# Second layer of a graph network: one wait for both halves of a round's gathered rows

## The chip, the core and the metric

The program runs on one core of a Trainium2 chip. The metric is the device time of one execution in microseconds (us). Below, PE is TensorE (the matmul engine), PEld its weight loads, DVE is VectorE, ACT is ScalarE, POOL is GpSimd and SP is SyncE. POOL issues the indirect DMAs that gather rows by an index; SP issues the plain loads and stores.

## The reference

A graph has 3125 nodes with 256 features and 50000 edges, sorted by destination. Two layers follow each other, each with a residual and a layer norm:

```
x = layernorm(x + layer0(x, ...))     # typed attention over the edges
x = layernorm(x + layer1(x, ...))     # the layer of this change
# layer1: relation r = edge_type_16, weight W[16, 256, 256], gate g[16, 256]
msg  = (x @ W[r])[src] * edge_weight * sigmoid(x @ g[r])[src]
agg  = segment_sum(msg, dst, n_nodes)
out1 = relu(agg)
```

Layer 1 is computed as a table of all gated messages, one row of 256 numbers for each pair of node and relation. Each edge then picks its row of that table, the row is multiplied by the edge's weight, and the rows are summed by destination.

## The kernel before

Destinations are cut into 26 rounds of 121 nodes (`ROUNDS`). A round owns up to 2048 edges, laid out as 128 partitions by 16 columns (`U`). While layer 0 runs, TensorE also makes the messages of layer 1 for the nodes that are ready, and SP stores them into a table in HBM (`message_table`). When all are stored, the second layer's own stage begins; it is the subject here, and rounds are counted from 0 below.

In that stage each engine runs its own program over the rounds, and semaphores tie them together. There are four buffers for the gathered rows and four for the weighted one-hot matrices (`LB` = 4; buffer `q` serves every fourth round).

- POOL, `gather_messages` (L646 to L655): before it fills a buffer again it waits until TensorE has summed the round that used it, that is the gather of round k waits for the sum of round k-4 (`l_agg`, L649). Then it issues 16 indirect DMAs (L651), each of 128 rows of 1 KB. The first eight raise one semaphore when they land, the last eight another: `l_landed[q][0]` and `l_landed[q][1]`.
- TensorE, `l1` (L947 to L956): waits that DVE has read the PSUM bank's last sum (`l_z`), that the one-hot matrices are there (`l_oh`), and for the first half of the rows; does eight matmuls; waits for the second half; does eight more. All 16 add into one PSUM bank of 121 by 256 (L954). Operands are fp32, and the profile shows two records (a weight load and a matmul, twice) for each of the 16, so 32 matmul records a round. The last matmul raises `l_agg`.
- DVE: `weigh_onehot` (L1518) makes the 16 one-hot matrices of the round two ahead, then `finish` (L1498) takes the sum out of PSUM with the relu and the residual (L1504), and does the layer norm. ACT gives the square root (L1176).
- SP loads the residual rows (L516) and stores the result (L522).

The order of each engine's work is the order of its program; `turns` (L128) runs rounds 0 to 5 as straight code, rounds 6 to 21 in a loop of four rounds a pass, and rounds 22 to 25 as straight code again.

Of the kernel before, what the change touches and what calls it, by code (L numbers as in the profile page):

```python
# [20 lines left out]
U = 16  # L21
# [131 lines left out]
def build(nc, x, nt_rows, rec, dst_lines, norm, dst_grid, Wk, Wq, Wv, Ratt, Rmsg, pri, Wa, skip, Wr, gate_w, out):  # L153
# [11 lines left out]
    with ctx:  # L165
# [6 lines left out]
        def sems(name, n):  # L172
            return [sem(f"{name}{k}") for k in range(n)]
# [165 lines left out]
        l_landed = [sems(f"l_landed{q}_", 2) for q in range(LB)]  # L339
# [344 lines left out]
        def _(pe):  # L684
# [262 lines left out]
            def l1(r):  # L947
                if r.refills:
                    pe.wait_ge(l_z, r.again)
                pe.wait_ge(l_oh, r.done)  # L950
                for u in range(U):
                    if u % (U // 2) == 0:
                        pe.wait_ge(l_landed[r.q][u * 2 // U], r.used)
                    last = mm(b_l[r.q][:NODES, 0:C], onehot_w[:, r.q, u, :], mrows[:, r.q, u, :],  # L954
                              start=(u == 0), stop=(u == U - 1))
                last.then_inc(l_agg, 1)  # L956
            pe.wait_ge(qe_used[1], ROUNDS * QB)
            turns(pe, l1)


# [719 lines left out]
```

## Time and profile before

| what | value |
|---|---|
| three runs | 1801.48, 1804.83, 1800.02 us; median 1801.48 |
| profiled execution, first to last instruction (span) | 1798.2 us |
| median less that span | 3.3 us |
| second layer's stage: first message gather to the end of the span | 1179.28 to 1798.2 us |
| PE busy over the span | 1322.6 us (74%) |
| PE records of L954 | 832, 276.1 us busy |
| POOL message gathers (L651) | 416, 395.7 us busy |
| mean TensorE clock granted over the span | 0.848 of full |

The profiled execution's own time is not listed apart from the three runs; its span is what the sums below are made on, and 3.3 us are added to compare with the median. A timeline row reads: start in us from the span's start, duration in us, engine, line, operation, output and inputs, shapes, how many instructions were merged, and in brackets how long the engine sat idle before and what ended that. "issue" there means that the engine waited for nothing that the profile shows; "remote" means a semaphore that another engine raised. A stretch row gives for each engine its busy time and number of instructions, then the granted TensorE clock as a share of full speed, the share of the DMA engines and GB/s.

### The profile page before, as it was taken

To read this page: it belongs to the slowest core of one execution; us is meant where nothing else is said; L and a number is where in the kernel's file an instruction comes from. 1 tells how busy PE (TensorE), PEld (TensorE's weight loads), DVE (VectorE), ACT (ScalarE), POOL (GpSimd) and SP (SyncE) were. 2 spreads that over 40 slices of the span, in tenths; PEclk is the share of its full clock that TensorE was granted. 3 is DMA by queue.
4 is the path that set the end of the run, shared out by engine and by line. 5 is a ranking of instruction groups with operands and counts; after the bars stand their busy time and mean duration, and the time that the engine had idled before them with its cause. 6 is when DMAs were issued, how large, how long until landed. Compare 5 with 4: busy or idle time off the path is not lost.

```text
span 1798.2 us, 21483 instructions
## 1 busy us (share of the span) xinstructions
PE 1322.6 (74%) x6758; PEld 1088.5 (61%) x6758; DVE 921.7 (51%) x1914; ACT 492.7 (27%) x1069; POOL 890.4 (50%) x905
## 2 busy tenths in 40 slices
PE   5799999458999999999999999943424444444444
PEld 4788888447878787878787888732313323332333
DVE  5744444468777777787878787221212222222222
ACT  3222222304454545454444444500000000000000
POOL 1041000476565656565656563057576666666661
PEclk9899999769999999999999999965556666666666
DMA  7454446566676767776767675333333333333331
GB/s 143 130 152 145 135 133 225 151 191 181 209 238 210 238 208 232 217 238 207 238 211 238 209 239 161 106 111 110 87 110 99 105 102 103 104 103 103 104 102 44
DMA packets 103851, 286.56 MB, mean 159 GB/s; under 512 B 20805, under 2 KB 40409, under 8 KB 100661
## 3 DMA queue, kind: packets, MB, share of 16 engines
q0 software_dynamic: 56032, 169.34, 31.5%
q1 hardware_dynamic: 47774, 116.71, 21.3%
q8 instruction: 19, 0.31, 0.1%
q14 instruction: 26, 0.20, 0.0%
HBM read 189.33 MB, written 96.65 MB: 159 GB/s over the span
## 4 chain that ended last, share of the span: by engine, by line
PE 56%; issue 24%; DVE 7%; DMA 6%; POOL 3%; ACT 1%; SPq 1%; another core or an unknown queue 1%; DVEq 0%; ACTq 0%; POOLq 0%
PE bank L954 14%; PE bank L837 11%; PE bank L865 10%; PE bank L795 5%; PE bank L729 5%; DMA kv_table<-tstage 4%; PE bank L783 2%; POOL kv L651 2%; PE bank L813 2%; PE bank L751 2%; PE bank L737 1%; DVE kv L1367 1%; PE bank L757 1%; POOL kv L637 1%; DVE S L1372 1%
## 5 line engine op out<-in xcount | busy, mean ns | idle before, releaser
L637 POOL DMA_INDIRECT kv<-kv_table,rows x416 | 458.6, 1102 | 304.9 <-PE bank L865 130.9
L651 POOL DMA_INDIRECT kv<-message_table,rows x416 | 395.7, 951 | 264.7 <-issue 123.5
L954 PE MATMUL bank<-kv,onehot_w 128*121 128x256 f32 x832 | 276.1, 463 | 336.7 <-issue 300.8
L954 PEld LDWEIGHTS bank<-kv,onehot_w 128*121 128x121 f32 x832 | 186.6, 226 | 426.2 <-issue 389.8
L837 PE MATMUL bank<-wr_r,x1T_r 128*121 128x512 f32 x1248 | 324.8, 403 | 2.2 <-ACT mstage L1098 2.2
L837 PEld LDWEIGHTS bank<-wr_r,x1T_r 128*121 128x121 f32 x1248 | 217.7, 183 | 51.9 <-ACT mstage L1098 3.3
L1504 DVE SCALAR_TENSOR_TENSOR z<-bank,xb 121x256 f32<-121x256 f32 x26 | 10.9, 420 | 429.7 <-remote 280.1
L1098 ACT ACTIVATE mstage<-bank,gate 121x256 f32<-121x256 f32 x416 | 171.0, 470 | 149.9 <-PE bank L837 137.3
L865 PE MATMUL bank<-kv,onehot_r 128*121 128x264 f32 x832 | 202.4, 392 | 0.0
L1176 ACT ACTIVATE sd<-mv,eps 121x1 f32<-121x1 f32 x26 | 7.7, 295 | 604.5 <-DVE mv L1510 513.4
L865 PEld LDWEIGHTS bank<-kv,onehot_r 128*121 128x121 f32 x832 | 150.3, 186 | 29.0
L1367 DVE TENSOR_TENSOR kv<-kv,bank 128x512 f32<-128x512 f32 x208 | 131.7, 674 | 47.4 <-PE bank L795 35.5
L795 PE MATMUL bank<-qb_r,onehotT_r 121*128 121x256 f32 x832 | 130.3, 301 | 14.6 <-DVE kv L1367 11.8
L1372 DVE TENSOR_REDUCE S<-kv 128x32 f32<-128x1024 f32 x104 | 127.1, 1222 | 10.7
L795 PEld LDWEIGHTS bank<-qb_r,onehotT_r 121*128 121x128 f32 x832 | 115.3, 199 | 19.8 <-issue 14.1
L1458 DVE TENSOR_TENSOR kv<-kv 128x1024 f32<-128x1024 f32 x104 | 120.4, 1220 | 12.8 <-ACT kv L1108 10.3
L1524 DVE TENSOR_SCALAR onehot_w<-iota_n,dstl,norms 128x121 f32<-128x121 f32 x416 | 111.1, 361 | 29.9 <-issue 18.5
L729 PE MATMUL bank<-xmT_r,w_r 128*128 128x484 f32 (+1 forms) x504 | 108.3, 377 | 10.5 <-DVE tstage L1299 8.4
L1056 ACT ACTIVATE onehotT_r<-bank 121x512 fp32r<-121x512 f32 x104 | 62.2, 598 | 178.0 <-PE bank L783 166.8
L729 PEld LDWEIGHTS bank<-xmT_r,w_r 128*128 128x128 f32 x504 | 91.8, 195 | 25.9 <-DVE tstage L1299 7.2
L751 PE MATMUL bank<-rel_r,kvT_r 128*121 128x384 f32 x312 | 65.1, 352 | 25.8 <-DVE kvT_r L1239 25.8
L783 PE MATMUL bank<-ident_r,onehot_r 128*121 128x128 f32 x416 | 71.3, 296 | 16.6 <-DVE onehot_r L1359 10.8
(135 smaller groups left out, 1397.7 us busy)
## 6 DMA issues: line engine op xcount, KB each, us to landing
message_table<-mstage SPq DMA_DIRECT2D x104, 484.0 KB
kv_table<-tstage SPq DMA_DIRECT2D x26, 1210.0 KB
kv<-kv_table,rows POOLq DMA_INDIRECT x416
kv<-message_table,rows POOLq DMA_INDIRECT x416
query_table<-qstage_r SPq DMA_DIRECT2D x26, 242.0 KB
qb_r<-query_table SPq DMA_DIRECT2D x26, 242.0 KB
kv<-in_Wr POOLq DMA_DIRECT2D x2, 2048.0 KB, 14.6
xb<-in_x SPq DMA_DIRECT2D x26, 121.0 KB
```

The costliest lines, as they stand in the source:

```text
L637: pool.indirect_dma_start(kv[:, n % 2, u, 0:2 * C], None, ktab, bass.IndirectOffsetOnAxis(ap=rows[:, 0, n, u:u + 1], axis=0)).then_inc(kv_ ...
L651: pool.indirect_dma_start(mrows[:, r.q, u, :], None, mtab, bass.IndirectOffsetOnAxis(ap=rows[:, 1, r.number, u:u + 1], axis=0)).then_inc(l ...
L729: last = mm(b[:, 0:plan.width], lhsT, rhs, start=(n == 0), stop=(n == len(terms) - 1))
L795: last = mm(b_qe[pr % 2][:, q * C:(q + 1) * C], onehotT_r[:, 2 * pr + q, :], qb_r[:, r.par, part, :], start=(part == 0), stop=(part == 1))
L837: last = mm(b_m[c % 2][:NODES, :], x1T_r[:, f.par, a, h, :], wr_r[:, w, h, 2 * c:2 * c + 2, :], start=(n == 0), stop=(n == len(terms) - 1))
L865: last = mm(b_agg[:NODES, 0:C + H], onehot_r[:, r.par, u, :].bitcast(F32), kv[:, r.par, u, C:ROW], start=(u == 0), stop=(u == U - 1))
L954: last = mm(b_l[r.q][:NODES, 0:C], onehot_w[:, r.q, u, :], mrows[:, r.q, u, :], start=(u == 0), stop=(u == U - 1))
L1098: last = a(mstage[:, b % 2, q % (RT // PARTS), :], b_m[c % 2][:NODES, k * C:(k + 1) * C], ACT.Copy, scale=gate[:NODES, f.par, q:q + 1])
L1367: ins = v.tensor_tensor(k, k, b_qe[pr % 2][:, :].rearrange("p (a c) -> p a c", a=2), ALU.mult)
L1372: v.tensor_reduce(S[:, :, u:u + 4].rearrange("p h u -> p u h"), kv[:, r.par, u:u + 4, 0:C].rearrange("p u (h d) -> p u h d", h=H), AX.X, A ...
L1458: v.tensor_tensor(w, w, e, ALU.mult).then_inc(weighted[g], 1)
L1524: last = v.tensor_scalar(onehot_w[:, r.q, u, :], iota_n[:, :], dstl[:, j, u], norms[:, j, u], ALU.is_equal, ALU.mult)
```

## The change

TensorE's wait for the second half of the rows is moved from the ninth matmul of a round to the first. Nothing else is changed: same gathers, same buffers, same matmuls in the same order.

```
                 pe.wait_ge(l_oh, r.done)
+                for half in range(2):
+                    pe.wait_ge(l_landed[r.q][half], r.used)
                 for u in range(U):
-                    if u % (U // 2) == 0:
-                        pe.wait_ge(l_landed[r.q][u * 2 // U], r.used)
                     last = mm(b_l[r.q][:NODES, 0:C], onehot_w[:, r.q, u, :], mrows[:, r.q, u, :],
                               start=(u == 0), stop=(u == U - 1))
                 last.then_inc(l_agg, 1)
```

On TensorE, at the start of the stage (rounds 0 and 1, which use buffers 2 and 3; `l_landed2_0` is the first half of buffer 2), the program's rows change as follows:

```order
-L954 MATMUL bank<-kv,onehot_w 121x256 [waits l_landed2_0,l_oh,qe_used1]
-L954 MATMUL bank<-kv,onehot_w 121x256 x7
-L954 MATMUL bank<-kv,onehot_w 121x256 [waits l_landed2_1]
-L954 MATMUL bank<-kv,onehot_w 121x256 x7
-L954 MATMUL bank<-kv,onehot_w 121x256 [waits l_landed3_0,l_oh]
-L954 MATMUL bank<-kv,onehot_w 121x256 x7
+L954 MATMUL bank<-kv,onehot_w 121x256 [waits l_landed2_0,l_landed2_1,l_oh,qe_used1]
+L954 MATMUL bank<-kv,onehot_w 121x256 x15
+L954 MATMUL bank<-kv,onehot_w 121x256 [waits l_landed3_1,l_landed3_0,l_oh]
+L954 MATMUL bank<-kv,onehot_w 121x256 x15
```

The matmuls stand where they stood; the second half's wait moved ahead of the first of them, so a round's 16 matmuls stand behind one set of waits. The programs of the other four engines are the same.

## Rows read from the trace of the kernel before

**Rows 1.** Costliest groups, second layer: line, operation, count, busy us, mean ns, idle before

```profile
L651 POOL DMA_INDIRECT kv<-message_table,rows x416 | 395.7, 951 | 264.7 <-issue 123.5
L954 PE MATMUL bank<-kv,onehot_w 128*121 128x256 f32 x832 | 276.1, 463 | 336.7 <-issue 300.8
```

**Rows 2.** Waits of POOL in the second layer: total us, times, longest

```profile
POOL kv L651 <- remote: 64.0, 10, 12.3
```

**Rows 3.** Timeline of POOL: first gather, then gathers around its stops, and the last

```profile
1179.28 1.00 POOL L651 DMA_INDIRECT kv<-message_table,rows  x1 [77.22 <-DMA message_table<-mstage]
...
1278.33 0.95 POOL L651 DMA_INDIRECT kv<-message_table,rows  x1 [0.30 <-issue]
1291.62 0.94 POOL L651 DMA_INDIRECT kv<-message_table,rows  x1 [12.35 <-remote]
...
1331.96 0.95 POOL L651 DMA_INDIRECT kv<-message_table,rows  x1 [0.30 <-issue]
...
1350.89 0.95 POOL L651 DMA_INDIRECT kv<-message_table,rows  x1 [0.30 <-issue]
1359.57 0.95 POOL L651 DMA_INDIRECT kv<-message_table,rows  x1 [7.72 <-remote]
...
1398.55 0.94 POOL L651 DMA_INDIRECT kv<-message_table,rows  x1 [0.30 <-issue]
1404.94 0.94 POOL L651 DMA_INDIRECT kv<-message_table,rows  x1 [5.45 <-remote]
...
1722.37 0.95 POOL L651 DMA_INDIRECT kv<-message_table,rows  x1 [5.51 <-remote]
...
1761.46 0.94 POOL L651 DMA_INDIRECT kv<-message_table,rows  x1 [0.31 <-issue]
```

**Rows 4.** Timeline of PE, start of the second layer

```profile
1190.98 6.29 PE L954 MATMUL bank<-kv,onehot_w 128*121 128x256 f32 x16 [19.12 <-DMA kv<-message_table,rows]
1200.89 6.47 PE L954 MATMUL bank<-kv,onehot_w 128*121 128x256 f32 x16 [3.61 <-DMA kv<-message_table,rows]
1211.09 6.48 PE L954 MATMUL bank<-kv,onehot_w 128*121 128x256 f32 x16 [3.73 <-DMA kv<-message_table,rows]
1220.92 6.69 PE L954 MATMUL bank<-kv,onehot_w 128*121 128x256 f32 x16 [3.36 <-DMA kv<-message_table,rows]
1231.45 0.76 PE L954 MATMUL bank<-kv,onehot_w 128*121 128x256 f32 x1 [3.83 <-DMA kv<-message_table,rows]
...
1291.33 8.98 PE L954 MATMUL bank<-kv,onehot_w 128*121 128x256 f32 x32 [0.62 <-issue]
```

**Rows 5.** Timeline of DVE and PE inside one run of gathers (1404.94 to 1444.75)

```profile
1418.49 0.34 DVE L1524 TENSOR_SCALAR onehot_w<-iota_n,dstl,norms 128x121 f32<-128x121 f32 x1 [1.05 <-issue]
...
1433.15 0.58 PE L954 MATMUL bank<-kv,onehot_w 128*121 128x256 f32 x1 [2.22 <-issue]
1435.95 0.58 PE L954 MATMUL bank<-kv,onehot_w 128*121 128x256 f32 x1 [2.22 <-issue]
...
1447.86 12.44 PE L954 MATMUL bank<-kv,onehot_w 128*121 128x256 f32 x45 [0.81 <-issue]
```

**Rows 6.** Timeline of DVE: it takes the sums of rounds 1, 3 and 9

```profile
1291.44 0.42 DVE L1504 SCALAR_TENSOR_TENSOR z<-bank,xb 121x256 f32<-121x256 f32 x1 [60.40 <-issue]
...
1330.50 0.42 DVE L1504 SCALAR_TENSOR_TENSOR z<-bank,xb 121x256 f32<-121x256 f32 x1 [26.77 <-issue]
...
1456.30 0.41 DVE L1504 SCALAR_TENSOR_TENSOR z<-bank,xb 121x256 f32<-121x256 f32 x1
```

**Rows 7.** Stretches: busy of PE, PEld, DVE, ACT, POOL (count), clock, DMA share, GB/s

```profile
1191.00:1231.00 40.00, 25.91 (x64) 18.90 (x64) 5.61 (x21) 0.29 (x1) 30.24 (x33) 0.67 0.38 112
1231.00:1279.00 48.00, 10.68 (x18) 5.26 (x19) 0.04 (x1) 0.00 (x0) 36.42 (x39) 0.50 0.36 105
```

**Rows 8.** Timeline of PE and DVE at the end of the span

```profile
1765.99 18.66 PE L954 MATMUL bank<-kv,onehot_w 128*121 128x256 f32 x76 [0.81 <-issue]
...
1784.75 0.42 DVE L1504 SCALAR_TENSOR_TENSOR z<-bank,xb 121x256 f32<-121x256 f32 x1 [4.77 <-PE bank L954]
...
1786.48 0.41 DVE L1515 TENSOR_SCALAR x<-z,mv,rstd 121x256 f32<-121x256 f32 x1
```

More of the change, by code:

```diff
@@ L950, in l1 @@
                 pe.wait_ge(l_oh, r.done)
+                for half in range(2):
+                    pe.wait_ge(l_landed[r.q][half], r.used)
                 for u in range(U):
-                    if u % (U // 2) == 0:
-                        pe.wait_ge(l_landed[r.q][u * 2 // U], r.used)
                     last = mm(b_l[r.q][:NODES, 0:C], onehot_w[:, r.q, u, :], mrows[:, r.q, u, :],
```

## The prediction

> **What bounds the kernel now.** The change touches only the second layer's stage, so I read the profile from there. The costliest groups [rows 1] show two engines that could set its pace: POOL with 416 gathers at a mean of 951 ns, and PE with 832 records, busy for 276.1 us but idle for 336.7 us before them. Of that idle time 300.8 us go to "issue": PE waited for nothing that the profile shows. A change to what PE waits for is therefore read with care: most of PE's idle time is not spent in the wait that is moved.
>
> POOL is the one that runs through. Its timeline [rows 3] steps at 1.25 us a gather (0.95 us and 0.30 us of issue), so a round of 16 takes 20.0 us. From the first gather at 1179.28 to the end of the last at 1762.40 are 583.1 us; its ten stops on other engines make 64.0 us of them [rows 2]. Gathers and these stops are the stage, and what follows the last gather is the tail, 1762.4 to 1798.2.
>
> What are the stops? POOL stops ahead of rounds 5, 8, 10, 12 and so on to 24, where it needs the sum of four rounds earlier. The first ends at 1291.62, just after DVE takes round 1's sum at 1291.44 [rows 3, 6]. What is odd is why the sum is so late: round 1's second half was landed when PE began on it at 1220.92, and its records end at 1227.6 [rows 4], yet DVE, idle for 60.40 us, gets the sum 64 us later [rows 6].
>
> The stretches show the reason's outline. While gathers run without a pause, PE's records thin out: 18 of them in the 48 us from 1231 to 1279, against 64 in the 40 us before [rows 7], and inside a later run of gathers one every 2.80 us with 2.22 us of issue before each [rows 5]. DVE's one-hot instructions, which wait for no data there, get gaps of 1.05 us too [rows 5]. A few us after the gathers pause, everything runs dense again: 32 records in 8.98 us from 1291.33 [rows 4], 45 in 12.44 us from 1447.86 [rows 5]. Something that the gathers load heavily slows PE's instructions and the handing over of its sums. I do not know what it is; the rows show its size. The stops grow with the run of gathers ahead of them: 12.35 us after 100.0 us of gathers, 7.72 after 60.2, 5.45 after 39.9 [rows 3]. That is 0.11 to 0.12 us of stop for each us of gathering, plus about 0.9 us a stop, whatever PE had reached by then. So the stage's length hangs on POOL's gathers, not on when PE begins a round.
>
> **The change part by part.** (a) *The wait moved in rounds 0 to 2.* Only at the start does PE wait for landings at all. It now takes halves as they land, at 1190.98, 1200.89, 1211.09, 1220.92 and 1231.45 [rows 4]. With one wait, round 0 begins at 1200.89 in place of 1190.98, 9.9 us later, and round 1 at 1220.92, 9.8 us later. It then runs 32 records without a pause, in 9 to 12.8 us (8.98 us as in [rows 4], or 6.29 + 6.47 us as now), so round 0 ends 2.5 to 6.3 us later than 1207.4, and round 1 by 1233.7 at the latest. Behind PE waits DVE, and then POOL, for round 1's sum; but POOL has 80 gathers to issue until 1279.28 in any case [rows 3], 45 us after that, and its stop of 12.35 us is on the line that the later stops fit. So the cover is POOL's gathering, and I take 0 us. If round 1's sum came late by the whole shift, the cost would be 9.9 us, and that is the upper bound. Below: the stop could shrink only if PE's late start took load off the gathers; even all of it is 12.35 us.
>
> (b) *The wait moved in rounds 3 to 25.* By then both halves have landed long before PE comes to the round. Round 9's gathers ended by 1399.5 [rows 3], and PE works on it until DVE takes its sum at 1456.30 [rows 6]; round 25's gathers end at 1762.40, and PE still has 76 records, more than two rounds, to do from 1765.99 on [rows 3, 8]. The moved wait is then met at once: 0 us in 23 rounds.
>
> (c) *The instructions that carry waits.* The second half's wait leaves a matmul in the middle of a round and joins up to three others ahead of the first one. Where one instruction cannot hold them all, PE gets about one more a round. No row shows its price. In a run of gathers one PE record and its weight load take 2.80 us [rows 5], so 1.4 us each is the upper bound, and 0 the lower; PE is not on POOL's path while the gathers run, so I take 0. If all ten stops grew by 1.4 us it would be 14 us.
>
> (d) *How stops fall.* Round 7's gathers begin at 1331.96 without a stop, and the sum that they need, round 3's, is taken at 1330.50 [rows 3, 6]: 1.5 us to spare. If the late start leaves PE a little behind, POOL stops there, after two rounds of gathers and not three. Stops would then be 12.35 + 10 x 5.5 = 67.4 us, 3.4 more than the 64.0 now. But only one round, not two, would follow the last stop: PE would have some 25 records fewer to do after the last gather (a round's 32 less the 7 that 20 us of gathers at 2.80 us would have let through), at 18.66/76 = 0.25 us each [rows 8] some 6 us, and the slow stretch there would be 2.3 us shorter. That nets about -5 us, with (a)'s few us on top some -3 us, 1798.5.
>
> The sum: 1798.2 + 0 (a) + 0 (b) + 0 (c) = 1798.2 us for the span, and 3.3 us on top as now: 1801.5, the median of the runs shown.
>
> **Two rules weighed.** The row: PE's first half of round 0 runs from 1190.98 to 1197.27 while the second half's gathers are in flight [rows 4]. The change gives this overlap up. The Trainium skill, DMA: Bandwidth & Descriptors, section "Rules for kernel authors", says to issue a DMA early, compute, and wait on its semaphore late, which speaks against the change. By that rule each round would lose its first half's matmuls, some 6.3 us in 26 rounds, 164 us and a total of 1965; by the rows it concerns rounds 0 to 2 alone.
>
> The other row is the granted clock, 0.67 of full from 1191 to 1231 (between the 1.2 and the 2.4 GHz level) and 0.50, the lower level, from 1231 to 1279 [rows 7]. That rule is a rival.
>
> **The rivals.** *Slower, the shift comes through:* round 1's sum decides when POOL goes on after round 4. If the slowing already holds when PE does rounds 0 and 1, round 1 is done late and POOL's first stop grows, up to 9.9 us: 1811.4. It decides from the point where PE still has round 1's matmuls to do when the gathers' load has cleared, at 1291. For it: PE does half of round 0 at full pace by 1197.3 now and would not. Against it: the dense pace after 1291 makes up 16 records in 4 us. *Slower, the added instructions:* 14 us by (c), 1815.5; against it, the stops of the later rounds keep to 5.4 to 5.5 us.
>
> *Faster, the clock:* one run of 32 records takes 8.98 us where two runs of 16 take 12.76 us [rows 4], as the clock stands higher in a long run. If that brought sums out earlier and shrank POOL's stops by a sixth to all of their 64.0 us, the time would be 1791 to 1737. The Trainium skill, TensorE: Matmul & The Clock Gate, section "HAM oscillation", recommends just this, to do the matmuls of a group together and not around DMA waits. Against it: only rounds 0 to 2 have such waits, and the stops follow the length of the gathers.
>
> *No effect because nothing there waits* is the forecast itself; the pairing of (d) is its variant.
>
> **How the numbers follow.** The three runs lie within 4.8 us, and about 0.3%, 5.4 us, can be told from no change. Chances: forecast 0.48; other pairing 0.24 (1793 to 1803, of it 0.04 below 1796); the shift comes through 0.13; added instructions 0.05; the clock or less load 0.10. So faster 0.14, same 0.68, slower 0.18. The range goes from 1794, the pairing's lower part, to 1812, the shift at its full price; it leaves out the clock rival and the added instructions, 0.15, and small ends of the rest.
>
> **What would show it.** PE's first record of the stage at about 1200.9, in one run of 32; POOL still at 1.25 us a gather; a first stop near 12 us, then stops of 5.4 to 5.5 us after every two rounds (or one of 7.7 first); PE thin inside the gathers as now. Wrong would be: a first stop of over 18 us, stops that no longer follow the length of the gathers, or PE dense inside them.

## The result and the profile after

The changed kernel took 1797.8 us (median; 1795.05 to 1801.88 over 12 runs) against 1801.99 us (1799.78 to 1805.81, 12 runs) of the kernel before on the same chip. The ratio is 0.9974, with a 95% interval of 0.9965 to 0.9983. That is a gain of 4.2 us, where no change was forecast. Two later comparisons, each beside its own runs of the kernel before, gave 0.9996 [0.9985, 1.0006] and 0.9987 [0.9977, 0.9997]: by the three intervals the gain lies between nothing and some 6 us, about what a measurement of this kernel can tell.

The profiled execution has a span of 1793.4 us. POOL first: its costliest group, which answers to [rows 1],

```profile
L651 POOL DMA_INDIRECT kv<-message_table,rows x416 | 394.8, 949 | 266.5 <-issue 122.8
```

and its waits for other engines in the second layer, which answer to [rows 2].

```profile
POOL kv L651 <- remote: 68.0, 12, 11.8
```

A gather takes as long as it did, and the stops have grown by 4.0 us. The next rows are POOL's timeline at its first three stops and the last gathers, which answer to [rows 3].

```profile
1259.54 0.94 POOL L651 DMA_INDIRECT kv<-message_table,rows  x1 [0.93 <-remote]
...
1291.19 0.94 POOL L651 DMA_INDIRECT kv<-message_table,rows  x1 [11.80 <-remote]
...
1330.22 0.94 POOL L651 DMA_INDIRECT kv<-message_table,rows  x1 [0.30 <-issue]
1336.52 0.95 POOL L651 DMA_INDIRECT kv<-message_table,rows  x1 [5.35 <-remote]
...
1381.90 0.95 POOL L651 DMA_INDIRECT kv<-message_table,rows  x1 [5.36 <-remote]
...
1744.58 0.94 POOL L651 DMA_INDIRECT kv<-message_table,rows  x1 [5.62 <-remote]
...
1763.46 0.95 POOL L651 DMA_INDIRECT kv<-message_table,rows  x1 [0.30 <-issue]
```

Count rounds at 20 us each. After 1291.19 come rounds 5 and 6, and POOL now stops ahead of round 7 at 1331.2, where it ran through before. From there it stops ahead of every odd round to 25: the last stop ends at 1744.58, and only round 25 is gathered after it. Before, the last stop ended at 1722.37, and rounds 24 and 25 followed it [rows 3]. From the first gather (1178.78) to the end of the last (1764.40) are 585.6 us in place of 583.1. What comes after is the other half of the sum, PE and DVE at the end, which answer to [rows 8].

```profile
1766.53 13.40 PE L954 MATMUL bank<-kv,onehot_w 128*121 128x256 f32 x47 [1.50 <-issue]
...
1780.03 0.42 DVE L1504 SCALAR_TENSOR_TENSOR z<-bank,xb 121x256 f32<-121x256 f32 x1 [4.77 <-PE bank L954]
...
1781.76 0.41 DVE L1515 TENSOR_SCALAR x<-z,mv,rstd 121x256 f32<-121x256 f32 x1
```

After the last gather PE has 47 records to do in one dense piece, where it had 76 [rows 8], and the tail from the last gather's end to the span's end is 29.0 us in place of 35.8. So +2.5 us in the gathers' stretch and -6.8 us in the tail: -4.3 us. (The stretch grew by less than the stops, as the gathers and the pauses between them took 1.6 us less.) (The span is 4.8 us shorter; the other half us is the first gather, which began that much earlier.) Now the start, which answers to [rows 4, 5].

```profile
1200.51 9.71 PE L954 MATMUL bank<-kv,onehot_w 128*121 128x256 f32 x32 [29.15 <-DMA kv<-message_table,rows]
1220.49 7.37 PE L954 MATMUL bank<-kv,onehot_w 128*121 128x256 f32 x20 [10.27 <-DMA kv<-message_table,rows]
...
1243.88 0.58 PE L954 MATMUL bank<-kv,onehot_w 128*121 128x256 f32 x1 [2.21 <-issue]
1246.68 0.58 PE L954 MATMUL bank<-kv,onehot_w 128*121 128x256 f32 x1 [2.21 <-issue]
...
1287.98 18.50 PE L954 MATMUL bank<-kv,onehot_w 128*121 128x256 f32 x66 [1.52 <-issue]
```

PE begins when round 0 is complete, does it in one run of 32, and gets through 20 of round 1's 32 records before it thins out to one per 2.80 us. The stretches, which answer to [rows 7], show how far behind that leaves it (busy time and count of PE, PEld, DVE, ACT, POOL, then clock, DMA share, GB/s).

```profile
1191.00:1231.00 40.00, 17.46 (x53) 13.20 (x53) 0.00 (x0) 0.00 (x0) 30.25 (x33) 0.65 0.37 105
1231.00:1279.00 48.00, 9.74 (x17) 4.63 (x17) 5.82 (x21) 0.29 (x1) 35.79 (x39) 0.52 0.37 108
...
1291.00:1331.00 40.00, 23.53 (x76) 15.87 (x76) 11.20 (x42) 0.59 (x2) 30.36 (x32) 0.71 0.40 113
```

70 records up to 1279, where there were 82. From 1279 to 1291 both kernels have 8; from 1291 to 1331 the kernel before has fewer than the 76 here:

```profile
1291.00:1331.00 40.00, 21.30 (x69) 14.97 (x69) 11.67 (x44) 0.59 (x2) 29.93 (x32) 0.67 0.39 111
```

That makes 154 by 1331 against 159 (a record that crosses a border counts twice; one by one they are 153 and 159). The sums that POOL needs, in DVE's timeline, answer to [rows 6].

```profile
1336.34 0.42 DVE L1504 SCALAR_TENSOR_TENSOR z<-bank,xb 121x256 f32<-121x256 f32 x1 [33.06 <-issue]
```

Round 3's sum is taken at 1336.34 and POOL goes on with round 7 at 1336.52. Before, the sum came at 1330.50, 1.5 us ahead of need [rows 3, 6]. Now it missed the moment, 1331.2, and came in the pause that this made.

### The profile page after: what moved, and what is told of

Its sections match the earlier page's. It is cut to its first block, busy times and chain, and to the rows that moved or that the text cites. A ratio compares the mean times of both kernels' runs of the same rounds, so it can differ in the third digit from the quotient of the medians.

```text
span 1793.4 us, 21502 instructions
## 1 busy us (share of the span) xinstructions
PE 1320.5 (74%) x6758; PEld 1086.3 (61%) x6758; DVE 922.8 (51%) x1914; ACT 493.5 (28%) x1069; POOL 888.6 (50%) x905
## 4 chain that ended last, share of the span: by engine, by line
PE 57%; issue 24%; DVE 7%; DMA 6%; POOL 3%; ACT 1%; SPq 1%; another core or an unknown queue 1%; DVEq 0%; ACTq 0%; POOLq 0%
PE bank L954 15%; PE bank L837 11%; PE bank L865 10%; PE bank L729 5%; PE bank L795 5%; DMA kv_table<-tstage 4%; PE bank L783 2%; PE bank L751 2%; PE bank L737 2%; POOL kv L651 2%; PE bank L813 1%; DVE kv L1367 1%; DVE S L1372 1%; POOL kv L637 1%; PE bank L757 1%
```

## The experiments

The theories had names in the expectations. **P**: the late start tips POOL's pairing of stops at round 7, and that alone gives the gain. **T**: the gain is in the tail, by how many rounds are gathered after POOL's last stop. **G**: the stops are made by the run of gathers, not by PE's work. **W**: whole rounds in one run help PE. Other letters (B, N, I, F, V) are explained in the expectations where they come up. All traces are of one execution of each kernel.

**One part of the change at a time, and the pairing forced.** Four kernels on one chip.

start_only, the new wait in rounds 0 to 2 alone (code shortened):

```
+  early = isinstance(r.i, int) and r.number < 3
+  if early:
+      for half in range(2): pe.wait_ge(l_landed[r.q][half], r.used)
-      if u % (U // 2) == 0:
+      if u % (U // 2) == 0 and not early:
```

> One wait for both halves in rounds 0 to 2 alone; rounds 3 to 25 wait half by half as before. Theory P (pairing): the change acts only through the late start, which makes POOL stop ahead of round 7 in place of round 8, so that one round of gathers and not two follows the last stop. It expects the changed kernel's time, 1797.8 us (1795 to 1800), stops ahead of rounds 5, 7, 9 ... 25, the last gather ending near 1764 and the last sum near 1780. Theory W (whole rounds: later rounds gain by one set of waits) expects the time of before, 1802 us, with the stops of before.

rest_only is the same with the test turned round: rounds 3 to 25 alone.

> One wait for both halves in rounds 3 to 25 alone; rounds 0 to 2 wait half by half as before. Theory P expects the time of before, 1802 us (1800 to 1804), with stops ahead of rounds 5, 8, 10 ... 24, as the first two sums come as early as before. Theory W expects the changed kernel's time, 1797.8 us.

before_stop7 is the kernel before, where POOL waits for one more sum ahead of round 7; after_stop6 is the changed kernel with one more ahead of round 6:

```
-  pool.wait_ge(l_agg, r.again)
+  pool.wait_ge(l_agg, r.again + (1 if r.number == 7 else 0))
```

> The kernel before, with TensorE waiting half by half everywhere; POOL waits ahead of round 7 for one sum more (round 4's and not only round 3's), so it stops there as in the changed kernel. Theory P expects that this alone gives the changed kernel's time, 1797.8 us (1795 to 1800), with two rounds of gathers between stops from round 5 on and one after the last stop. Theory W, and a theory that the late start itself helps, expect 1802 us or more, since a stop is added and TensorE is unchanged.

> The changed kernel, but POOL waits ahead of round 6 for one sum more (round 3's), so the later stops fall ahead of rounds 8, 10 ... 24 as in the kernel before. Theory P expects the changed kernel's gain to go: a stop of about 3 us after 20 us of gathers, then stops of 5.5 us, two rounds after the last stop, 1801 to 1804 us. Theory W expects the gain to stay but for that one stop: 1798 to 1801 us.

Measured: start_only 1802.22 us, ratio 0.9992 [0.9982, 1.0003]; rest_only 1802.94, 0.9998 [0.9984, 1.0013]; before_stop7 1803.87, 1.0003 [0.9994, 1.0013]; after_stop6 1800.43, 0.9986 [0.9975, 0.9997]. None has a gain as large as the change's first one, and P fails: start_only, rest_only and before_stop7 do stop ahead of round 7, yet come back to even rounds at 10. That rest_only stops there (for 5.41 us) speaks against P in a second way, as its PE starts as early as in the kernel before. POOL's timeline of start_only shows how:

```profile
1340.51 0.95 POOL L651 DMA_INDIRECT kv<-message_table,rows  x1 [5.38 <-remote]
...
1383.80 0.95 POOL L651 DMA_INDIRECT kv<-message_table,rows  x1 [3.23 <-remote]
...
1408.58 0.95 POOL L651 DMA_INDIRECT kv<-message_table,rows  x1 [5.01 <-remote]
```

After the stop ahead of round 7 that ahead of 9 is only 3.23 us; POOL stops again one round later, and from there ahead of 12, 14 and so on to 24. T fits the four traces: even pairing goes with the sum of before (see the table below). One ratio does not fit well: that of after_stop6 leaves out 1. Its trace is of the slowest of its 12 executions (1806.53 us), and whether the others stop ahead of the same rounds is not known. W falls with rest_only, which runs rounds 3 to 25 whole and gains nothing.

**The tail alone.** before_stop25 leaves PE as before and gives POOL a stop ahead of round 25 (the same edit, with 25 for 7). after_mid25 is the changed kernel with a stop in the middle of round 25's gathers, PE taking that round by halves; before_mid25 is the kernel before with the same stop:

```
   for u in range(U):
+      if r.number == ROUNDS - 1 and u == U // 2:
+          pool.wait_ge(l_agg, r.number - 1)
       pool.indirect_dma_start(mrows[:, r.q, u, :], None, mtab,
```

> The kernel before, TensorE waiting half by half everywhere; POOL waits ahead of round 25, the last, for one sum more (round 22's and not only round 21's), so one round follows its last stop. Theory T expects gathers and stops of 585.6 to 587 us, a tail of 27 to 30 us and a time 3 to 8 us below before (1795 to 1800), with no change on TensorE at all. Theory W (TensorE's longer runs are the gain) expects an added stop of about 3 us and 1804 to 1807 us.

> The changed kernel, but POOL waits between the two halves of the last round's gathers for the sum of round 23, and TensorE takes that last round half by half. Theory T, taken further: TensorE keeps its dense pace through shorter runs of gathers, so less is left after the last gather; gathers and stops 2 to 3 us longer, tail 24 to 26 us, 1 to 4 us below the changed kernel. If the tail is fixed by something else (the store of the result, say), it is 2 to 3 us slower than the changed kernel.

> The kernel before, TensorE half by half as it was, with one wait added for POOL: between the two halves of round 25's gathers it waits for the sum of round 23. Theory T (what stands on TensorE when POOL's last gather ends sets the tail; the rest of the stage goes by the gathers and their stops): the added stop gives one more pause in the last stretch; first gather to last gather end some 585 to 590 us in place of 583, tail some 19 to 23 us in place of 36, time 1789 to 1796, ratio 0.994 to 0.998, about as the changed kernel with the same stop, although TensorE's waits are not changed. Rival (the gain of the changed kernel with that stop rests on TensorE's whole rounds): this one gains nothing, 1799 to 1804.

Measured: before_stop25 1796.73 us, 0.9981 [0.9968, 0.9994]; after_mid25 1792.72, 0.9950 [0.9936, 0.9964]; before_mid25 1795.7, 0.9954 [0.9940, 0.9968]. A longer stretch of gathers (592.0, 589.6 and 592.0 us) is more than paid for by tails of 22.0, 19.1 and 19.5 us. T holds without the change: before_mid25, which stops ahead of even rounds to 24 like the kernel before, gains as much by the wait in the middle of round 25 as the changed kernel does. before_stop25 shows something else too. Up to round 24 it is the kernel before, yet its trace stops ahead of 5, 7, 9 and so on to 23: the odd pairing, without the change. So its gain is not that of the added wait alone, which made the stop ahead of 25 9.95 us long. PE's last rows in before_mid25:

```profile
1764.40 14.81 PE L956 MATMUL bank<-kv,onehot_w 128*121 128x256 f32 x62
1781.18 3.71 PE L956 MATMUL bank<-kv,onehot_w 128*121 128x256 f32 x16 [1.96 <-DMA kv<-message_table,rows]
```

The pause lets PE catch up, and only half a round is left when the last rows land. after_mid25 and before_mid25 are the fastest kernels here that compute the whole result (their intervals overlap); after_mid25 is faster than the kernel before and, with after_again measured beside it on the same chip, than the changed one.

**The size of the change's gain.** The changed kernel twice more:

> The changed kernel once more, beside the three that follow. Theory T (tail): it is faster only because one round of gathers, not two, follows POOL's last stop. It expects some 4 us less than the kernel before (ratio about 0.9975), with gathers and stops together taking about 585.6 us (2.5 more than before) and 29 us from the end of the last gather to the end of the span (7 less than before). If a trace shows two rounds after the last stop, T expects that run within 2 us of before.

> The changed kernel once more, to measure the size of its gain a third time (0.9974 and 0.9996 of the kernel before so far). Theory T: in the trace one round after POOL's last stop (stops ahead of rounds 5, 7, 9 and so on to 25), tail 29 to 30 us, first gather to last gather end 585 to 588 us, ratio 0.997 to 1.000. Rival (the pairing is by chance from run to run): stops ahead of even rounds, tail 36 us, ratio 1.000.

Measured: 1799.24 us, 0.9996, and 1800.91 us, 0.9987 (intervals above). Both traces have the odd pairing. The time from the first message gather to the span's end leaves out what the earlier stages vary by (that gather starts between 1177.9 and 1186.9 us in these traces). Worked out from the first gather, the last gather's end and the span:

| kernel | last stop ahead of | gathers' stretch | tail | sum, us |
|---|---|---|---|---|
| before | 24 | 583.1 | 35.8 | 618.9 |
| start_only | 24 | 583.2 | 35.9 | 619.1 |
| rest_only | 24 | 583.3 | 36.9 | 620.2 |
| before_stop7 | 24 | 583.1 | 35.8 | 618.8 |
| after_stop6 | 24 | 583.2 | 37.2 | 620.4 |
| changed kernel, three traces | 25 | 585.6, 587.9, 585.7 | 29.0, 29.9, 29.3 | 614.6, 617.8, 615.0 |
| before_stop25 | 25 | 592.0 | 22.0 | 613.9 |
| after_mid25 | mid 25 | 589.6 | 19.1 | 608.7 |
| before_mid25 | mid 25 | 592.0 | 19.5 | 611.5 |

Even pairing 618.8 to 620.4, odd pairing 614.6 to 617.8: with one trace each, the sign is plain and the size is 1 to 6 us. In after_again the gathers' stretch was 2 us longer; 1.6 us of it are longer stops (69.6 us in all), and why they were longer is not known.

**What makes the stops.** The step that failed rests on this. First, half_matmuls: the changed kernel without the second eight matmuls of each round (half of the edges left out). half_rows: each gather takes 512 bytes of a row (half of each row is left out, and the same indices name other rows). paced: POOL writes a 32 by 1 tile after each gather.

> The changed kernel without the matmuls of each round's second half (eight of 16 are left out; all rows are still gathered and waited for). Theory G (POOL's stops are made by the run of gathers): the stops stay, about 5.5 us after 40 us of gathers, and gathers and stops together stay at 583 to 586 us; the tail gets shorter by up to 9 us. Theory I (the stops are made by the number of TensorE's instructions): TensorE has half as many, so the stops fall to half or go, and the stage shortens by 30 to 60 us.

> The changed kernel; each gather moves 128 rows of 512 bytes in place of 1 KB (half of a row's columns are gathered, by the same indices, so from other rows; the matmuls are the same and read what stands in the buffer for the rest). Rival B (the gathers' bytes load what slows TensorE and DVE): stops of POOL fall to half or less, 2 to 3 us after 40 us of gathers, and first gather to last gather end to 550 to 560 us. Rival N (the number of gathers, or of their rows, does it): stops stay at 5 to 6 us, first gather to last gather end 583 to 590 us, time within 0.3% of the changed kernel. If the whole of the stops goes, first to last gather end is 520 us.

> The changed kernel; POOL writes a small tile of its own (32 partitions by 1) after each message gather, which puts a pause of some 0.1 us between gathers. Theory G (work that the run of gathers holds up is given back in the next pause, at about 0.115 us of pause for each us of gathers): pauses of 0.1 to 0.15 us a gather do the work of the stops; the stops of 5.5 us shrink to under 2 us, first gather to last gather end stays between 575 and 595 us, TensorE runs no more than a round behind the gathers, the tail falls to 18 to 25 us, time 1783 to 1795. Rival (the slowing ends only when the gathers have stopped for some us together): the stops stay at 5.5 us, and the pauses are added to them, 416 x 0.1 = 40 us or more: 1835 and above.

half_matmuls took 1787.98 us (two runs; 0.9923 [0.9903, 0.9943]), its gathers' stretch 583.4 us with 61.7 us of stops, in six pieces of up to 12.5 us: the stretch that G expects, but not its stops of 5.5 us. The time fell by the tail, 21.5 us. half_rows took 1800.91 us (0.9980 [0.9969, 0.9992]): 583.3 us, stops of 5.6 to 5.7 us from round 12 on. So bytes do not make the stops (B falls). It also fell back to stops ahead of even rounds, with a tail of 35.4 us, although PE's waits are those of the change.

paced took 1801.37 us (0.9984 [0.9972, 0.9996]). Its waits of POOL:

```profile
POOL kv L652 <- issue: 50.5, 294, 0.2
POOL pace L655 <- issue: 44.3, 70, 1.6
POOL kv L652 <- remote: 26.8, 10, 3.0
```

The stops fell from 68.0 to 26.8 us while the stretch stayed at 587.1 us: the pauses did take the place of the stops, as G said, and were not added to them. But stops of 2.4 to 3.0 us were left, ahead of even rounds to 24, and the tail was 34.1 us, not 18 to 25. That part of the expectation, and the time, missed.

Then the gathers' rows and the other engines' instructions. few_rows: gathers of 64 rows, PE sums over those 64 partitions (half of the edges left out). few_onehots: VectorE makes a round's 16 one-hot matrices by two instructions over all 16; few_half is few_onehots with the first eight matmuls alone (half of the edges left out). The edit of the one-hots, shortened:

```
-  for u in range(U):
-      last = v.tensor_scalar(onehot_w[:, r.q, u, :], iota_n[:, :], dstl[:, j, u], norms[:, j, u], ALU.is_equal, ALU.mult)
-  last.then_inc(l_oh, 1)
+  o = onehot_w[:, r.q, :, :]
+  d, w = (t[:, j, :].rearrange("p j u -> p (j u)").unsqueeze(2).broadcast_to([P, U, NODES]) for t in (dstl, norms))
+  v.tensor_tensor(o, iota_n[:, :].unsqueeze(1).broadcast_to([P, U, NODES]), d, ALU.is_equal).then_inc(l_hot, 1)
+  dve.wait_ge(l_hot, r.done)
+  v.tensor_tensor(o, o, w, ALU.mult).then_inc(l_oh, 1)
```

> The changed kernel; each gather takes rows for 64 of its 128 partitions, and TensorE sums over those 64 (the other half of the edges is left out); the number of gathers and of instructions stays. If the number of gathers makes the stops: POOL still at 1.25 us a gather, stops 5 to 6 us, first gather to last gather end 580 to 590 us. If the rows do: POOL at 0.7 to 1.0 us a gather, and stops of half the size or less by each us of gathering, first gather to last gather end 300 to 450 us; time 1500 to 1670.

> The changed kernel, with VectorE's 16 one-hot instructions of a round made by 2 (a compare and a product over all 16 columns, same numbers). Theory I (beside the gathers each engine begins only one instruction per 1.4 us once a stock of some tens is used up, and the stops refill it): TensorE still needs 64 a round (32 records and 32 weight loads), so it sets the sums as before; stops stay at 5 to 6 us, first gather to last gather end 580 to 588 us, ratio to the kernel before 0.995 to 1.001. Rival V (VectorE's instructions set the stops): stops under 3 us, first to last gather end under 560 us, time under 1780 us.

> The same, and TensorE does only the first eight matmuls of each round (the other eight groups of edges are left out of the sums). Theory I (the number of instructions that both engines must begin makes the stops): TensorE needs 32 and VectorE some 8 in place of 22 a round; the stops shrink to under 30 us in all, first gather to last gather end 520 to 555 us, time 1730 to 1765. Theory G (the gathers alone set it, 0.115 us of stop for each us of gathering): stops 60 to 68 us in all, first to last gather end 580 to 588 us, time 1785 to 1795.

few_rows took 1813.3 us (1.0056 [1.0035, 1.0078]). A gather now steps at 1.21 us, not at 0.7 to 1.0, and the stops grew to 6.5 to 8.4 us, so that the stretch is 585.8 us again. The rows do not make them either. The time is longer because of the tail, 42.7 us at the lower clock (granted 0.50 in it, where the kernel before had a mean of 0.74 in its tail).

few_onehots took 1819.39 us (1.0090 [1.0068, 1.0111]) and few_half 1800.06 us (0.9976 [0.9953, 0.9999]). Stops fell to 35.3 and 18.4 us, but the stretch grew to 616.0 and 598.0 us. POOL's timeline of few_half shows what came in their place:

```profile
1435.01 2.00 POOL L651 DMA_INDIRECT kv<-message_table,rows  x1 [0.30 <-issue]
1437.31 0.95 POOL L651 DMA_INDIRECT kv<-message_table,rows  x1 [0.30 <-issue]
1438.56 2.71 POOL L651 DMA_INDIRECT kv<-message_table,rows  x1 [0.30 <-issue]
1441.58 1.99 POOL L651 DMA_INDIRECT kv<-message_table,rows  x1 [0.30 <-issue]
```

and VectorE's, at the same time:

```profile
1434.01 2.18 DVE L1529 TENSOR_TENSOR onehot_w<-onehot_w,norms 128x1936 f32<-128x1936 f32 x1
...
1438.29 2.16 DVE L1526 TENSOR_TENSOR onehot_w<-iota_n,dstl 128x1936 f32<-128x1936 f32 x1
1440.57 2.18 DVE L1529 TENSOR_TENSOR onehot_w<-onehot_w,norms 128x1936 f32<-128x1936 f32 x1
```

Of the 63 gathers of few_half that overlap a wide instruction, 49 take 1.8 to 2.95 us in place of 0.95; the 353 others all keep to 0.95 or 0.96. What theory I and its rivals forecast was mixed with that, so three more took instructions away without wide ones. half_both: eight one-hots and eight matmuls a round; one_each: one and one; half_onehots: eight one-hots, each used by two of the 16 matmuls. They leave out half, 15 of 16, and (in half_onehots) mix the weights of half of the edges.

> The changed kernel; VectorE makes only the first eight one-hot matrices of a round, TensorE does only the first eight matmuls (half of the edges are left out of the sums). Theory I (the number of instructions to be begun beside the gathers makes the stops): stops under 30 us in all, first gather to last gather end 520 to 555 us, time 1725 to 1765. Theory F (a floor of 1.40 us for each gather, whatever POOL's own time for one; 416 x 1.402 = 583 us): first to last gather end 582 to 590 us, stops 60 to 68 us in all, in fewer and longer pieces, time 1780 to 1795.

> The changed kernel; one one-hot matrix and one matmul a round (15 of 16 groups of edges are left out of the sums), so that TensorE and VectorE have next to nothing to begin. Theory I: no stops, first gather to last gather end 520 to 525 us, time 1710 to 1730. Theory F: 582 to 590 us from first to last gather end, with POOL held for some 63 us in a few pieces although nothing is left to do on the other engines; time 1775 to 1790.

> The changed kernel; VectorE makes only the first eight one-hot matrices of a round, TensorE does all 16 matmuls and uses these eight twice (so the sums weigh half of the edges by other edges' weights). Theory I: TensorE's 64 instructions a round still set the sums: stops of 5 to 6 us, first to last gather end 580 to 588 us. Rival V (VectorE's number sets the stops): stops under 40 us in all, first to last gather end under 560 us. Theory F: 582 to 590 us, as I says here.

half_onehots took 1798.91 us (0.9994 [0.9983, 1.0005]), stops of 5.7 to 5.9 us, stretch 587.1 us: VectorE's number does not set the stops (V falls). half_both took 1788.97 us (0.9940 [0.9926, 0.9955]), stretch 575.1 us, stops 55.1 us: less than the floor that F gives and far more than I gives. one_each took 1763.09 us (two runs; ratio 0.9809 [0.9744, 0.9874]); its stretch is 555.4 us, between I and F again. Its POOL never waits for a sum, yet after 181 gathers at 1.25 us it begins to falter:

```profile
1403.18 1.03 POOL L651 DMA_INDIRECT kv<-message_table,rows  x1 [0.30 <-issue]
1405.21 1.94 POOL L651 DMA_INDIRECT kv<-message_table,rows  x1 [1.00 <-issue]
...
1428.31 1.25 POOL L651 DMA_INDIRECT kv<-message_table,rows  x1 [1.56 <-issue]
```

From 1405.21 to the end at 1733.03 its last 235 gathers take 327.8 us, 1.395 us each. With full work on PE the stretch is 583.1 us for 416, 1.402 us each. So neither theory stands as put: fewer instructions on PE and VectorE together do shorten the stops, against F, but a run of gathers does not keep to 1.25 us without end even with hardly any, against I. What works at that rate stays open.

## Why the prediction was wrong

The forecast was no change, 1801.5 us; measured was -4.2 us, which (d), "other pairing", described and which I gave 0.24. **The step that failed is the choice between the two pairings**: the sum was made with POOL stopping ahead of the same even rounds as before. The pairing had 1.5 us to spare at round 7, by [rows 3, 6], and I held the late start to be covered by POOL's 80 gathers until 1279. The cover is real for the first stop, and not for this one: that the stops follow the gathers "whatever PE had reached by then" does not hold for whether POOL stops ahead of round 7.

- (a) The late start: round 0 began at 1200.51 (predicted 1200.9) and ran in one run of 32, and the first stop was 11.80 us (predicted near 12). Round 1 was to end by 1233.7; PE thinned out after 20 of its records, and its last one ended at 1261.97. What I missed is that PE does not make this up under the gathers: 70 records by 1279 against 82, and 153 against 159 by 1331. The lag was costed at 0 at the stop where it was hidden, while the same lag came due two rounds later. A stop of 0.93 us ahead of round 4 is also new.
- How five or six records decide about round 7: round 3's last record, the 128th, had ended at 1301.61 before and at 1303.85 now, long before the sum was taken (1330.50 and 1336.34). Counted in the traces, a sum that comes under the gathers once PE has thinned out is taken when PE has begun 31 further records (11 such cases in the 13 traces that have all matmuls and no pauses or wide one-hots, each at 31): round 0's at 63 in the changed kernel (1259.30), round 3's at 159 in the kernel before. By that, PE must have begun 159 when POOL needs the sum. The kernel before had 159, before_mid25 160 and before_stop7 159, and their sums of round 3 came in time. The three traces of the changed kernel had 151 to 153, after_mid25 148, start_only and half_rows 149, and all of these stopped; but so did rest_only with 156 and before_stop25 with 152, where PE starts early. The late start makes the stop sure in these traces, but the kernel before stood at the edge and can fall either way. Why a sum trails by 31 records, and why the odd pairing then holds in some runs and not in others, is not shown.
- (b) From round 3 on the moved wait costs nothing: rest_only has the time of before.
- (c) The added instructions cost nothing that can be seen: PE's slow pace is 2.80 us a record as before.
- (d) The price of the other pairing came out at -4.3 us from the first gather to the span's end, where -5 was worked out and -3 with the late start: stops 68.0 us (67.4 predicted), 29 fewer records after the last gather (25 predicted). The size was right; the sum left it out.
- The slower rivals did not come. The faster clock did not decide: start_only and rest_only run whole rounds, and neither gains.
- The rule of the Trainium skill, DMA: Bandwidth & Descriptors, section "Rules for kernel authors", to wait late, would have made it 1965 us by the prediction's working. The trace does not bear that out: PE's waits for these rows grew from 33.7 to 39.4 us, all ahead of rounds 0 to 2, and no run here lost time that can be told from noise to the earlier wait.

What the experiments add is that the pairing is not a safe gain. It is set by margins of a few us at rounds 7 to 10: start_only, rest_only and half_rows stopped ahead of round 7 too and came back to even rounds, and before_stop25 was odd without the change. All three traces of the changed kernel stayed odd, and in one of the three comparisons the gain could not be told from nothing. So the odd pairing's price is shown; that the change brings it, and not chance, is likely by these traces but not shown.

## What to carry to other kernels

Where a producer stops every second round, look at which round the last stop precedes: what is queued on the consumer when the last transfer is issued is the tail, and one wait placed there on purpose (after_mid25, -0.5%) is worth more than a pairing that falls by chance. When an edit is costed at nothing because other work hides it, follow the lag to every later place with a small margin, not to the first one alone. To compare runs that differ by a few us, measure from the start of the stage that was changed.

## What was not expected of the hardware

While gathers of 128 rows are issued without a pause, PE goes from dense records to one per 2.80 us (a weight load and a matmul, 1.40 us each), VectorE to one instruction per some 1.40 us (0.34 us and a gap of 1.05), and in one_each POOL itself to 1.395 us a gather. Halving bytes or rows leaves the whole stretch where it was (583.3 and 585.8 us), and pauses between gathers do the work of the stops (paced). That these three come to nearly one pace is what the rows show; that they wait for one thing is only argued. The transfers are unlikely to be it: the DMA share is 0.37 in the stretch from 1231 to 1279 us, and 0.21 in half_rows. Nor does the profile show instruction loading to be busy: in the DMA view of the changed kernel from 1180 to 1420 us its queues moved 5 packets,

```profile
q0 software_dynamic: 8309, 22.71, 33.3%
...
q8 instruction: 3, 0.05, 0.1%
q14 instruction: 2, 0.02, 0.0%
```

as packets, MB and share of the 16 engines.

The other surprise was few_onehots: two wide instructions on VectorE stretched most gathers beside them from 0.95 us to between 1.8 and 2.9 us, and the kernel got slower by 0.9% with 14 instructions a round fewer. The Trainium skill, SBUF — State Buffer, section "Who interferes with whom", says that a VectorE instruction with two inputs in SBUF contends with a GpSimd instruction that reads SBUF. The trace agrees: the narrow one-hots, with one such input and scalars, left the gathers at 0.95 us, and the wide compare and product, with two inputs each, held most of the gathers beside them for a good part of their own 2.2 us. No run changed the number of inputs alone.
